# A small transformer step on one core: the query projections reordered, the router fed from raw rows, the last two attention tiles interleaved

### What is the reference?

```python
# x: (16, 64, 128); third layer: 16 heads of 64, rotary positions, windowed causal softmax
qh = _rope((q @ wq.T).reshape(b, l, H, DH)); kh = _rope((k @ wk.T).reshape(b, l, H, DH))
scores = jnp.einsum('bhqd,bhkd->bhqk', qh, kh) * DH ** (-0.5)
probs = jax.nn.softmax(jnp.where(window_mask, scores, -1e+30), axis=-1)
out = jnp.einsum('bhqk,bhkd->bhqd', probs, vh) @ wo.T
# fourth layer, on the layer norm of x: every token goes to the one expert of its largest logit
logits = xf @ Wr.T + br
expert_idx = jnp.argmax(logits, axis=-1)
h = jax.nn.relu(jnp.einsum('td,efd->etf', xf, W1) + b1[:, None, :])
y = jnp.einsum('etf,edf->etd', h, W2) + b2[:, None, :]
out = y[expert_idx, jnp.arange(xf.shape[0])]
# L1: x = x + attention(_layernorm(x), ctx); then x = x + ffn(_layernorm(x))
```

### Which lines change?

- Queries: the four cosine/sine buffer pairs of units 7 and up take turns by four and not by two; the second half of the layer norm moves from VectorE to ScalarE and its transposes behind query unit 10; the value projections of tiles 6 and 7 move to banks 6 and 7 and behind query unit 13 and the second score pass; `normalise(0)` moves ahead of the last rotary unit.
- Router: the rows are transposed raw, the router's weights have their mean taken off (`wr`), and the logits are multiplied by the row's inverse deviation afterwards. The normalised copy of the row goes. The routing is done in groups of 3, 3, 1 and 1 tiles in place of 4, 3 and 1.
- Last two tiles: half of the diagonal copies go to VectorE, tile 6 has its own buffer for the attended rows, tiles 5 and 6 project into bank 3, and the attention of tiles 6 and 7 stands between the halves of the projections before it.

The diff, cut to its core:

```diff
         pT = r3[:, 3072:4096].rearrange("p (h m) -> p h m", h=H1)
-        o1T = xnT[:].rearrange("p (c m) -> p c m", c=8)
-        rc = [r3[:, n:n + 1024].rearrange("p (o n) -> p o n", o=2) for n in (6144, 4096)]
-        rs = [r3[:, n:n + 1024].rearrange("p (o n) -> p o n", o=2) for n in (7168, 5120)]
+        o1T = [w.rearrange("p (c m) -> p c m", c=8) for w in (xnT[:], r2[:, 8192:9216])]
+        turning = ((r3, 6144), (r3, 4096), (r2, 8192), (r2, 10240))
+        rc = [w[:, n:n + 1024].rearrange("p (o n) -> p o n", o=2) for w, n in turning]
+        rs = [w[:, n + 1024:n + 2048].rearrange("p (o n) -> p o n", o=2) for w, n in turning]
         ysb = r2[:, 4096:4096 + NB * D].rearrange("p (b d) -> p b d", b=NB)
         xsT = r2[:, 6144:6144 + NB * P]
...
         sm1, rc1 = small[:, 172:188], small[:, 0:16]
...
-            return ps[:, 7 if t < 4 else 1, 0:P]
+            return ps[:, 7 if t < 4 else 4 if t in (5, 7) else 1, 0:P]
...
-            return 3 if 4 <= t < NT - 1 else 2, t * E1
+            return 2, t * E1
+        def project_bank(t):
+            return 3 if t in (5, 6) else 6
...
-            return 2 if t == 6 else 0
+            return 6 if t >= 6 else 0
...
-                r = unit % 2 if unit >= 2 * HG - 1 else 0
+                r = turning_of(unit)
...
-            for unit in range(2 * HG, 3 * HG + 2):
+            for unit in range(2 * HG, 3 * HG + 1):
                 rotate(unit, to_queries)
...
             shift(0)
+            rotate(3 * HG + 1, to_queries)
+            shift(1)
             rotate(3 * HG + 2, to_queries)
-            shift(1)
             rotate(3 * HG + 3, to_queries)
...
-            scatter(0, 0, 4)
+            scatter(0, 0, 3)
+            scatter(1, 3, 2)
             row_inverse_root(NT - 1)
-            scatter(1, 4, 3)
-            scatter(2, 7, 1)
+            scatter(1, 5, 1)
+            scatter(2, 6, 1)
+            scatter(3, 7, 1)
...
-            copy_norm(1)
+            act.wait_ge(xnT_made, 3)
+            nc.scalar.copy(xnT[:, 0:512], ps[:, 4]).then_inc(xnT_ready, 1)
+            act.wait_ge(shiftn_ready, 3)
+            scale_and_shift(1).then_inc(xn_ready, 1)
+            act.wait_ge(xnT_made, 4)
+            nc.scalar.copy(xnT[:, 512:1024], ps[:, 5]).then_inc(xnT_ready, 1)
...
+            def copy_attended(t, halves):
+                act.wait_ge(o1T_made, t + 1)
+                if t == 6:
+                    act.wait_ge(rot_done, 4 * HG)
+                for u in range(halves):
+                    nc.scalar.copy(o1T[t == 6][:, :, 64 * u:64 * u + 64], ps[:, 6 + u].rearrange("p (c m) -> p c m", m=64)).then_inc(o1T_ready, 1)
...
-            for t in range(NT):
-                if t + 1 < NT:
-                    exponents(t + 1)
-                diagonal(t)
+            for t in range(NT - 2):
+                exponents(t + 1)
+                diagonal(t, 2)
                 if t >= 1:
                     copy_residual(t - 1)
                 if t >= 2:
-                    copy_row_norm(t - 2)
-                act.wait_ge(o1T_made, t + 1)
-                for u in range(2):
-                    nc.scalar.copy(o1T[:, :, 64 * u:64 * u + 64], ps[:, 6 + u].rearrange("p (c m) -> p c m", m=64)).then_inc(o1T_ready, 1)
-                if t == NT - 1:
-                    copy_row_norm(NT - 2)
-                    copy_residual(NT - 1)
-                    copy_row_norm(NT - 1)
+                    copy_turned_rows(t - 2)
+                if t == NT - 3:
+                    exponents(NT - 1)
+                copy_attended(t, 2)
+            diagonal(6, 1)
+            copy_attended(6, 2)
+            diagonal(7, 1)
+            copy_residual(5)
+            copy_turned_rows(4)
+            copy_attended(7, 1)
+            copy_turned_rows(5)
+            copy_residual(6)
+            copy_turned_rows(6)
+            copy_residual(7)
+            copy_turned_rows(7)
...
-                r = unit % 2 if unit >= 2 * HG - 1 else 0
-                if unit >= 2 * HG:
-                    dve.wait_ge(rot_done, unit - 1)
+                r = turning_of(unit)
+                if unit >= 2 * HG + 3:
+                    dve.wait_ge(rot_done, unit - 3)
+                elif unit >= 2 * HG - 1:
+                    dve.wait_ge(rot_done, 2 * HG - 1)
...
-            link(nc.vector.tensor_tensor(x[:].rearrange("p (a j d) -> p j a d", a=2, j=4),
-                                         x[:].rearrange("p (a j d) -> p j a d", a=2, j=4),
-                                         ps[:, 4:8, 0:256].rearrange("p j (a d) -> p j a d", a=2), ALU.add))
...
+            for h in range(2):
+                new = x[:, 512 * h:512 * h + 512].rearrange("p (j d) -> p j d", j=4)
+                link(nc.vector.tensor_tensor(new, new, ps[:, 4:8, D * h:D * h + D], ALU.add))
+                if h == 0:
+                    moments(0)
+            nc.vector.scalar_tensor_tensor(wr, ps[:, 4, 2 * D:2 * D + E1], -CD / D, cols[:, COL_WR:COL_WR + E1], ALU.mult, ALU.add).then_inc(wr_ready, 1)
+            apply_norm(0).then_inc(xn_ready, 1)
             moments(1)
-            apply_norm(0).then_inc(xn_ready, 1)
-            apply_norm(1).then_inc(xn_ready, 1)
-            dve.wait_ge(sort_in, 16)
-            nc.vector.tensor_copy(tri[:], rows[:, SORT_TRI:SORT_TRI + P]).then_inc(tri_ready, 1)
-            nc.vector.memset(ones[:], 1.0).then_inc(tri_ready, 1)
-            nc.vector.tensor_copy(base[:], rows[:, SORT_BASE:SORTS]).then_inc(tri_ready, 1)
+            rotary(2 * HG - 1)
+            fold_mean(1)
...
+            def rest_of_diagonal(t):
+                dve.wait_ge(pT_made, t + 1)
+                dve.wait_ge(o1T_made, t)
+                for u in range(2):
+                    nc.vector.tensor_copy(pT[64 * u:64 * u + 64].rearrange("p (i h) m -> p i h m", h=2)[:, :, 1],
+                                          ps[64:128, 4:6].rearrange("p a (i m) -> p (a i) m", m=P)[:, :, 64 * u:64 * u + 64]).then_inc(pT_rest, 1)
...
-            def row_norm(t):
-                dve.wait_ge(xr_rstd, t + 1)
-                if t >= 2:
-                    dve.wait_ge(xrT_made, t - 1)
-                nc.vector.tensor_scalar(xr[:, t % 2], xp[t][:, 0:D], xp[t][:, MEAN:MEAN + 1], xp[t][:, RSTD:RSTD + 1], ALU.subtract, ALU.mult).then_inc(xr_ready, 1)
...
+                dve.wait_ge(xr_rstd, t + tiles)
                 dve.wait_ge(route_ready, n + 1)
                 bank, c = logits_at(t)
-                nc.vector.tensor_tensor(rl[:, t:t + tiles], ps[:, bank, c:c + tiles * E1].rearrange("p (t e) -> p t e", e=E1),
-                                        over(rows[:, ROW_BR:ROW_BR + E1], tiles), ALU.add).then_inc(route_read, 1)
-                dve.wait_ge(route_read, n + 1)
+                if tiles == 1:
+                    link(nc.vector.scalar_tensor_tensor(rl[:, t], ps[:, bank, c:c + E1], xp[t][:, RSTD:RSTD + 1], rows[:, ROW_BR:ROW_BR + E1], ALU.mult, ALU.add))
+                else:
+                    link(nc.vector.tensor_tensor(rl[:, t:t + tiles], ps[:, bank, c:c + tiles * E1].rearrange("p (t e) -> p t e", e=E1),
+                                                 each(xp_rstd[:, t:t + tiles], E1), ALU.mult))
+                    link(nc.vector.tensor_tensor(rl[:, t:t + tiles], rl[:, t:t + tiles], over(rows[:, ROW_BR:ROW_BR + E1], tiles), ALU.add))
...
-            for unit in range(2 * HG - 1, 3 * HG + 2):
+            for unit in range(2 * HG, 3 * HG + 2):
                 rotary(unit)
             dve.wait_ge(mask_in, 16)
             mask_and_max(0)
             rotary(3 * HG + 2)
             mask_and_max(1)
+            normalise(0)
             rotary(3 * HG + 3)
-            normalise(0)
-            for t in range(NT):
-                if t + 2 < NT:
-                    mask_and_max(t + 2)
-                if t >= 2:
-                    row_norm(t - 2)
-                if t + 1 < NT:
-                    normalise(t + 1)
+            for t in range(NT - 2):
+                mask_and_max(t + 2)
+                normalise(t + 1)
                 if t >= 1:
                     row_moments(t - 1)
-                if t == NT - 1:
-                    find_slots(0, 0, 4)
-                if t == NT - 2:
-                    route(0, 0, 4)
-                    pick(0, 4)
-            row_norm(NT - 2)
-            route(1, 4, 3)
-            pick(4, 3)
-            row_moments(NT - 1)
-            find_slots(1, 4, 3)
-            row_norm(NT - 1)
-            route(2, NT - 1)
-            pick(NT - 1, 1)
-            find_slots(2, NT - 1, 1)
-            bank, c = rank_at(2)
+            sum_rows(7)
+            rest_of_diagonal(6)
+            scale_rows(7)
+            route(0, 0, 3)
+            pick(0, 3)
+            rest_of_diagonal(7)
+            find_slots(0, 0, 3)
+            row_moments(5)
+            dve.wait_ge(o1T_made, NT)
+            nc.vector.tensor_copy(o1T[0][:, :, 64:128], ps[:, 7].rearrange("p (c m) -> p c m", m=64)).then_inc(o1T_rest, 1)
```

(196 more changed lines are left out.)

26 lines of the change are left out of this document (19 added, 7 removed).

### Where does the old version spend its time?

One profiled execution on the slowest core, in us unless ns is written; L12 is line 12 of the kernel. 1 busy time (PEld: TensorE's weight loads), 2 busy tenths in 40 slices (PEclk: granted clock), 3 DMA queues, 4 the chain that ended last, 5 costly groups with the idle time before them and its releaser, 6 DMA issues. The chain is left out here.

```text
span 231.5 us, 7641 instructions
## 1 busy us (share of the span) xinstructions
PE 174.7 (75%) x3175; PEld 126.4 (55%) x3175; DVE 157.0 (68%) x345; ACT 94.0 (41%) x170; POOL 91.2 (39%) x88
## 2 busy tenths in 40 slices
PE   0078698489999698998718997987895207999991
PEld 0064444224455444444507986976885206899990
DVE  2879698816546379897999788888544344577860
ACT  2562014325232303113114754768862022577740
POOL 2500434133234323998863342243016610055554
PEclk9999589859999979999955799999999655599997
DMA  6809099999999970000000000009801102220000
GB/s 242 333 3 350 28 386 430 420 422 360 420 305 257 170 121 0 3 0 3 6 0 6 3 3 6 3 6 362 365 6 35 49 24 68 54 68 27 22 18 7
DMA packets 12289, 31.19 MB, mean 135 GB/s; under 512 B 1360, under 2 KB 8530, under 8 KB 9952
## 3 DMA queue, kind: packets, MB, share of 16 engines
q1 hardware_dynamic: 11376, 29.54, 37.5%
q0 software_dynamic: 736, 1.07, 1.4%
q10 hardware_dynamic: 144, 0.11, 0.2%
HBM read 27.17 MB, written 4.00 MB: 135 GB/s over the span
## 5 line engine op out<-in xcount | busy, mean ns | idle before, releaser
L338 POOL TENSOR_TENSOR r<-r 128x512 f32<-128x512 f32 x16 | 20.3, 1271 | 48.8 <-DVE r L584 48.6
L397 POOL DMA_INDIRECT out<-r,token x15 | 14.7, 979 | 28.1 <-DVE token L805 26.7
L583 DVE TENSOR_TENSOR r<-ps,con 128x1024 f32<-128x1024 f32 x16 | 19.5, 1219 | 8.7 <-PE ps L839 5.5
L363 POOL TENSOR_TENSOR r<-r,small 128x1024 f32<-128x1024 f32 x8 | 15.3, 1919 | 17.1 <-DVE small L690 17.1
L428 ACT COPY r<-ps 128x1024 f32<-128x1024 f32 x8 | 8.1, 1013 | 32.6 <-PE ps L832 32.6
L490 ACT COPY r<-ps 64x512 f32<-64x512 f32 x32 | 18.5, 578 | 5.6 <-PE ps L1026 5.0
L339 POOL TENSOR_TENSOR r<-r 128x512 f32<-128x512 f32 x16 | 20.4, 1272 | 0.0
L1148 PE MATMUL ps<-r 128*128 128x128 f32 x120 | 18.9, 308 | 1.3 <-ACT r L522 1.3
L584 DVE TENSOR_TENSOR r<-ps,con 128x1024 f32<-128x1024 f32 x16 | 19.4, 1215 | 0.0
L1148 PEld LDWEIGHTS ps<-r 128*128 128x128 f32 x120 | 17.2, 221 | 2.4 <-ACT r L522 2.4
L1016 PE MATMUL ps<-r 32*64 32x64 f32 x1024 | 14.3, 243 | 4.6 <-issue 2.1
(11 more groups left out here) (168 smaller groups left out, 340.8 us busy)
## 6 DMA issues: line engine op xcount, KB each, us to landing
r<-in_w SPq DMA_DIRECT2D x16, 1024.0 KB, 7.5
r<-in_fw SPq DMA_DIRECT2D x2, 2048.0 KB, 10.5
sorted_x<-rows SPq DMA_DIRECT2D x1, 2423.5 KB, 21.9
r<-sorted_x SPq DMA_DIRECT2D x15, 65.5 KB, 1.8
x<-in_x SPq DMA_DIRECT2D x1, 512.0 KB, 3.8
cx<-in_ctx SPq DMA_DIRECT2D x1, 512.0 KB, 5.3
cxT<-in_ctxT SPq DMA_DIRECT2D x1, 512.0 KB, 6.1
wk<-in_wk SPq DMA_DIRECT2D x1, 512.0 KB, 6.7
```

Of the source, the lines that this page charges most:

```text
L338: nc.gpsimd.tensor_tensor(dst(n, 2 * c), rc[r][:, 0], rs[r][:, 1], ALU.subtract)
L363: nc.gpsimd.tensor_tensor(sm[:, t % 3], sm[:, t % 3], each(mx1[:, t % 2], S), ALU.subtract).then_inc(s1_shifted, 1)
L583: nc.vector.tensor_tensor(rc[r].rearrange("p o (b s) -> p (o b) s", s=S), src, over(cos, 16), ALU.mult)
```

### How fast was the old version?

| what | before |
|---|---|
| median of 3 executions | 232.04 us (231.49 to 233.65) |
| the profiled execution: its own time | 233.27 us |
| the profiled execution: span of the profile | 231.5 us |
| TensorE (PE) busy, share of the span | 174.7 us, 75% |
| VectorE (DVE) busy | 157.0 us, 68% |
| ScalarE (ACT) busy | 94.0 us, 41% |
| GpSimd (POOL) busy | 91.2 us, 39% |
| mean granted clock of TensorE | 0.884 |
| granted clock, 120 to 130 us / 130 to 180 us | 0.51 / 1.00 |
| granted clock, 180 to 200 us | 0.55, then 0.50 |

### What was expected?

No single engine is full; the programs' orders make chains of waits that bound the kernel. The terms 2.8 - 1.25 + 1.85 = 3.4 us saved gave 228.6 us, range 225.8 to 230.8.

### Faster or slower?

Change in run time: +5.6%.

The changed kernel takes 247.12 us (median of 10 executions, 243.23 to 251.04), the kernel before 232.73 us beside it (230.73 to 234.85): slower, ratio 1.056, 95% interval 1.049 to 1.062. The profiled execution took 243.90 us, with a span of 242.1 us against 231.5.

What follows compares the result with a forecast made beforehand.

Steps and rivals of the forecast that it cites:

- The query stretch brings tile 0 about 4 us forward: Queries up to tile 0's transposes: about 4 us sooner, from 1.3 us, 2.4 us and a little from GpSimd's earlier shift.
- the first scores 1.3 us earlier: Query stretch: one value-projection pass moved behind the first scores and rotary paced by four buffers start them 1.3 us earlier.
- the sum of its rows, done ahead of the last rotary unit, 2.4 us: VectorE before tile 0's transposes: summing ahead of a unit of two products, about 1.22 us each, gives 2.4 us.
- The rounds of tiles 1 to 5 keep their length: Attention rounds of tiles 1 to 5: length unchanged, as the full copies and matmuls in them stay.
- Of the gain, all but some 1.2 us reaches the inverse root of tile 6: Tail: work of tiles 6 and 7 moves ahead of tile 6's projection; of 4 us some 2.8 reach its root.
- The root still stands ahead of all scatters, and five of them ahead of the last root cost 1.25 us: GpSimd's tail: tile 6's root before any scatter still gates; five scatters, not four, precede the last root, costing 1.25 us.
- The shorter chain behind the last root saves 1.85 us: Router, last root to pick: norm, transpose, copy and logits leave the chain; about 1.85 of 2.9 us go.
- The sorted blocks only start earlier: Sorted blocks behind the router: they only start earlier; no further term in the sum.
- The other side that the prediction named: Last two tiles: crossed ScalarE/VectorE half-copy waits and shared banks cancel the queries' gain, five scatters on top; 233 us, no separate chance.

### Why was the prediction wrong?

The forecast was 228.6 us, the kernel took 247.12. The main cause is a wait that the prediction never put in its sum. The change moved three small operations on sort constants, with the wait for their load, ahead of the bias additions that end the second layer. The load is issued behind a 2.4 MB fill and a mask whose issue holds SyncE for 14.02 us, and lands at 85.0 us; VectorE idled 10.34 us for it, and TensorE, ScalarE and GpSimd waited for VectorE. Three runs show it. Those four lines moved alone in the kernel before took it from 233.29 to 243.00 us (ratio 1.047). Put back in the changed kernel they took it from 247.12 to 240.97 (ratio to the kernel before 1.035 in place of 1.056). With the operations left early but the load issued ahead of the fill it took 239.03 (ratio 1.021). So this wait is worth 6 to 10 us of the 14 between the medians, and 5 to 11 us of some 13 by the ratios.

Point by point:

- *What moves ahead of the third layer is left out of the sum.* This is the step that failed first and most. The change puts the wait on the constants ahead of the additions, and the trace before shows the load issued at 79.43 us and landing 7.0 us later, while the first of those additions started at 76.17. These three numbers give a wait of about 10 us at the new place; at the old one the landing was 2.2 us early. From the last transposes ahead of the additions to the third layer's start it took 12.5 us, 3.5 before, and 3.6 with the four lines put back.
- *The query stretch brings tile 0 about 4 us forward: the first scores 1.3 us earlier, and the sum of its rows, done ahead of the last rotary unit, 2.4 us.* It did not; it lost 1.1 us. Counted from the third layer's start the first scores came after 24.8 us (23.7 before): moving the transposes of the norm's second half held up ScalarE, which had to copy the values of tile 5 behind them, and TensorE idled 1.59 us for that copy and VectorE 1.66 us for TensorE. From the first scores to the first transposes it took 15.3 us, as before, so nothing of the 2.4 us arrived. The values of tile 7 were projected behind the second scores, but ScalarE's list still copied them ahead of the exponents of tile 0: it waited 7.92 us for that projection, and VectorE 2.81 us for the exponents. That wait alone was not what lost the time. With the constants put back and the exponents first, the transposes came 14.8 us after the first scores, and 14.9 without that edit, as they then waited for the last query unit ahead of them in TensorE's list. The two medians, 238.94 and 240.97 us, lie further apart than that, but the traces differ where the edit changes nothing. With the sum put behind the last rotary unit again the median rose by 2.6 us, close to the 2.4 forecast; yet the first transposes came 6.0 us later, and from the third layer's start to the end only 0.3 us were left of it, so the agreement of the two numbers is luck.
- *The rounds of tiles 1 to 5 keep their length.* Right: 33.8 us from the transposes of tile 1 to those of tile 6, 33.9 before. But the round of tile 0 was left out, and it grew from 7.3 to 9.5 us, as the last rotary unit now stands in it.
- *Of the gain, all but some 1.2 us reaches the inverse root of tile 6.* The interleaving cost more: from the transposes of tile 6 to that root 13.3 us, against 10.6 before, so 2.7 and not 1.2.
- *The root still stands ahead of all scatters, and five of them ahead of the last root cost 1.25 us.* Right: from the first scatter to the last root 6.27 us against 5.00. With the constants put back, the exponents first and the first three scatters ahead of the root of tile 6, the last scatter came 20.6 us after the transposes of tile 6, and 25.4 with the scatters behind it, so this list was what bound the tail. The time fell from 238.94 to 236.76 us by the medians, within the noise of the ratios (1.030 and 1.024).
- *The shorter chain behind the last root saves 1.85 us.* Right in size: 3.45 us from its start to the pick before, 1.67 after, and 5.65 us to the last scatter before, 3.42 after.
- *The sorted blocks only start earlier.* They started later, and then took 1.8 us less, since the full clock came sooner (granted clock 0.50, 0.77 and 1.00 by stretches of 4 us from the first block on, against 0.50, 0.50, 0.68 and 1.00 before); in the version with GpSimd's list reordered, 2.1 of the 3.6 us won ahead of them were lost again, as it came later there.

The other side that the prediction named, crossed waits of the shared copies at 233 us, was real but a fraction of the loss. What stays open: with the constants put back, the exponents first and the scatters reordered, the kernel still took 236.76 us against 232.79. Without the last of the three edits some 3.2 us lay between the third layer's start and the transposes of tile 1, where TensorE stood idle 0.80, 1.59 and 1.28 us for a bank, the copy of the values of tile 5 and another bank, and 2.80 us in the first round; no run isolated these.

### What carries over to other kernels?

A small copy is as expensive as the wait in front of it: before moving one, look up when its load is issued and lands, and compare with the new place. When a job moves later in one engine's list, look up which list consumes it: everything behind the consumer there waits too. Mending one such wait wins only what the next one leaves, so look for what would release the instruction next. Count a reorder from a common start to the next point that all engines share, and credit an edit only with what changes in the stretch that it touches: here two traces differed by 2.3 us where the edited stretch gave 0.2.

### What did the runs show of the hardware?

- A DMA issue can hold its engine: the issue of a 128 KB load behind the 2.4 MB fill took 13.6 to 15.1 us of SyncE in all eight traces, while most others took 0.3 to 0.5 us, and so delayed whatever SyncE issued next by as much. A load of 139 KB issued ahead of the fill took 0.43 us to issue. No run left the fill out, so that the fill is the reason is likely and not shown.
- The half clock at the start of the sorted blocks lasted about 4 us longer in some versions than in others with equal work in the first 4 us (0.50, 0.74, 1.00 against 0.50, 0.50, 0.62, 1.00 by stretches of 4 us), and what lies behind the last scatter took 2.1 us longer with it (46.8 against 44.7 us). So 3.6 us won ahead of it showed as 1.5 in the span.
- The same twelve query matmuls, behind the same idle time of 1.59 us, took 5.42 us in four versions of the changed kernel and 7.11 us, at a granted clock of 0.76, in two others; one of the two has the same lists up to that point as one of the four, so no edit made the difference.
